# Moving one sequence's layer norm from the first FFN into the state-space stage

**Profiler page.** The page is one execution under the profiler, slowest core; times in us unless marked ns, Lnnn a source line. Parts: engine busy times, 40 slices in busy tenths (PEclk is TensorE's granted clock), DMA queues, the critical chain, the costliest instruction groups (busy, mean ns, idle before and its releaser), DMA issues. The chain is left out here.

```text
span 729.8 us, 13032 instructions
## 1 busy us (share of the span) xinstructions
PE 706.8 (97%) x3800; PEld 575.4 (79%) x3800; DVE 626.0 (86%) x1503; ACT 573.8 (79%) x1095; POOL 239.2 (33%) x389
## 2 busy tenths in 40 slices
PE   5899999999999999999999999999999999999998
PEld 3688778788788877777888888888778887887886
DVE  3578887999999989967689899899869989998996
ACT  3676677988988899767787787787678889888885
POOL 2346455000003200015767767767740000510000
PEclk9999999999999999999999999999999999999999
DMA  9000012655455455400000000000045465655751
GB/s 270 8 2 3 5 37 63 228 187 179 171 181 187 171 173 181 145 0 2 1 1 1 4 3 1 9 4 1 32 171 210 174 200 189 200 190 171 224 196 54
DMA packets 29380, 77.19 MB, mean 106 GB/s; under 512 B 4899, under 2 KB 9726, under 8 KB 29310
## 3 DMA queue, kind: packets, MB, share of 16 engines
q1 hardware_dynamic: 29156, 76.36, 30.9%
q10 hardware_dynamic: 154, 0.00, 0.0%
HBM read 73.73 MB, written 2.62 MB: 105 GB/s over the span
## 5 line engine op out<-in xcount | busy, mean ns | idle before, releaser
L709 ACT ACTIVATE s_ring<-ps,b1T 128x512 f32<-128x512 f32 x256 | 171.5, 688 | 35.0 <-PE ps L1686 33.8
L1165 DVE SCALAR_TENSOR_TENSOR s_ring<-s_ring,top_col,r_all 128x1024 f32<-128x1024 f32 x128 | 165.5, 1293 | 18.9 <-ACT s_ring L709 18.2
L1177 DVE TENSOR_TENSOR s_lo<-s_ring,s_hi 128x1024 fp32r<-128x1024 f32 x126 | 153.8, 1220 | 3.8 <-ACT s_hi L715 3.8
L715 ACT ACTIVATE s_hi<-s_ring 128x1024 fp32r<-128x1024 f32 x128 | 135.1, 1055 | 8.5 <-DVE s_ring L1165 7.5
L1684 PE MATMUL ps<-ffn_hi,w_hi 128*128 128x512 f32 x256 | 103.3, 404 | 0.0
L1660 PE MATMUL ps<-s_hi,w_hi 128*128 128x512 f32 x256 | 101.6, 397 | 1.4 <-DVE s_lo L1177 1.2
L1662 PE MATMUL ps<-s_hi,w_lo 128*128 128x512 f32 x256 | 101.2, 395 | 0.0
L1686 PE MATMUL ps<-ffn_hi,w_lo 128*128 128x512 f32 x256 | 101.1, 395 | 0.0
L1685 PE MATMUL ps<-ffn_lo,w_hi 128*128 128x512 f32 x256 | 101.1, 395 | 0.0
L1661 PE MATMUL ps<-s_lo,w_hi 128*128 128x512 f32 x256 | 100.8, 394 | 0.0
L525 POOL TENSOR_TENSOR ramp<-upto,dt_a 128x512 f32<-128x512 f32 x32 | 33.0, 1043 | 84.1 <-PE ps L1662 72.7
(11 more groups left out here) (263 smaller groups left out, 1547.4 us busy)
## 6 DMA issues: line engine op xcount, KB each, us to landing
r_all<-route_dram SPq DMA_DIRECT2D x128, 512.0 KB, 4.0
out_dram<-X SPq DMA_DIRECT2D x7, 256.0 KB, 4.5
X<-in_L_attn_a_x_dram SPq DMA_DIRECT2D x1, 1536.0 KB, 10.0
rows_f<-route_dram SPq DMA_DIRECT2D x48, 32.0 KB, 2.9
w_rows<-in_L_ffn_mlp_w_dram SPq DMA_DIRECT2D x1, 1024.0 KB, 6.4
route_dram<-route_cols SPq DMA_DIRECT2D x64, 8.0 KB, 1.5
X<-in_L_attn_a_x_dram SPq DMA_DIRECT2D x2, 256.0 KB, 3.0
ssm_rows<-in_L_attn_b_W_in_dram SPq DMA_DIRECT2D x1, 384.0 KB
```

The lines of the kernel that those rows point to most:

```text
L709: eng.activation(s_ring[q % NR][:, e % 2, :], bank(e % 4), ACT.Silu, bias=b1T[:, e:e + 1], scale=ALPHA).then_inc(F["act"], 1)
L715: eng.activation(s_hi[q % NR][:, :, :], s_ring[q % NR][:, :, :], ACT.Copy).then_inc(F["hi"], 1)
L1165: eng.scalar_tensor_tensor(out=s_ring[q % NR][:, :, :], in0=s_ring[q % NR][:, :, :], scalar=top_col[:, 0:1], in1=r_all[q % NR][:, :, :], o ...
L1177: eng.tensor_tensor(s_lo[q % NR][:, :, :], s_ring[q % NR][:, :, :], s_hi[q % NR][:, :, :].bitcast(F32), ALU.subtract).then_inc(F["lo"], 1)
```

**Timings so far.**

| what | value |
|---|---|
| median of 3 runs | 733.94 us |
| the profiled execution's own time | 731.54 us |
| its span | 729.8 us |
| TensorE matmul busy | 706.8 us (97%), 3800 instructions |
| VectorE busy | 626.0 us (86%) |
| ScalarE busy | 573.8 us (79%) |
| GpSimd busy | 239.2 us (33%) |
| granted TensorE clock | full in all 40 slices |
| GpSimd power of the norm, L505 (`ln_rs<-ln_ve,mhalf`) | 8 times, median 1014 ns |
| GpSimd add ahead of it, L503 (`ln_ve<-ln_mv,eps`) | 8 times, median 201 ns |

**Computes.**

```python
x = L0_attn_a_x                                   # (8, 512, 128) float32
x = x + attn_a(_layernorm(x))
x = x + ffn(_layernorm(x))                        # F1: 16 experts, top 4 routed, all computed
x = x + attn_b(_layernorm(x))                     # the state-space stage
x = x + ffn(_layernorm(x))                        # F2

def _layernorm(x, axis=-1, eps=1e-05):
    m = jnp.mean(x, axis=axis, keepdims=True)
    v = jnp.var(x, axis=axis, keepdims=True)
    return (x - m) / jnp.sqrt(v + eps)

def attn_b(u):                                    # state-space block, per sequence
    zxbcdt = einsum('bld,ed->ble', u, W_in)       # z, xBC, dt
    dt = softplus(dt + dt_bias)
    xBC = silu(conv4(xBC))
    # recurrence over time, gate by silu(z), RMS norm
    return einsum('ble,de->bld', g, W_out)
```

**Modification.** The stats and the normalisation of sequence 1 leave the hook of F1 on VectorE (they stood at pairs (4, 6) and (7, 4)), and `ssm_norm(1)` leaves its place after F1's last router work on GpSimd. All three go to step 0 of the state-space stage, where the condition `i >= 1` becomes `i >= 0`. There `ssm_stats(1)` is VectorE's first work after the last sum of F1; `ssm_xn(1)` follows `cb_out(0, 0)` and comes ahead of `grams(0, odd, 0)`. On ScalarE `dt_exp(0)` goes one pair earlier, from (6, 3) to (6, 2).

```diff
@@ GpSimd, after_first
                 router_chain(R, NB - 1)
                 router_stash(R, NB - 1)
-                if F is F1:
-                    ssm_norm(1)
@@ GpSimd, state-space step
-                if first and i >= 1:
+                if first and i >= 0:
                     ssm_norm(i + 1)
@@ ScalarE, late_router
-                elif F is F1 and (b, q) == (6, 3):
+                elif F is F1 and (b, q) == (6, 2):
                     dt_exp(0)
@@ VectorE, late_router
-                elif F is F1 and (b, q) == (4, 6):
-                    ssm_stats(1)
-                elif F is F1 and (b, q) == (7, 4):
-                    ssm_xn(1)
```

**Outcome.** New time over old: 1.0062, so slower.

The changed kernel takes 737.75 us (736.94 to 739.01), against 733.94 us (731.54 to 734.85), each a median of 5 executions: 3.8 us more, ratio 1.0062 with the 95% interval [1.0044, 1.0082]. The profiled execution has a span of 735.7 us against 729.8.

What follows compares the result with a forecast made beforehand. TensorE was taken to set F1's pace with gapless matmuls. Step 0's 3.3 us delay, less a 1.58 us wait, left about 1.6 us, 1.4 net: 733.94 + 1.4 = 735.3 us, range 732.5 to 738.0.

Steps and rivals of the forecast that it cites:

- F1 gives nothing back: In F1, taking stats and normalisation off VectorE gains nothing, at most 0.5 us, since TensorE waited for its split only once.
- The earlier dt_exp costs nothing: In F1, dt_exp one pair earlier on ScalarE, which has room on either side, changes the time by nothing.
- The chain is exposed and costs about 1.6 us: In step 0, stats, power and normalisation delay TensorE's transposition by 3.3 us; the 1.58 us xb_tok wait leaves about 1.6 us.
- Some of it comes back later, 0.2 us: Later in step 0, where TensorE is not gapless, part of the 1.6 us is regained, leaving 1.4 us net.
- normalising takes 1.11 us: In step 0, VectorE's normalisation of sequence 1 takes 1.11 us, as in F1, ending at about 331.1 us.
- The strongest way to the other side: In step 0, VectorE's order passes the delay to u_low, convolution taps and later chunks: 4 us or more, 738 us.

**Why the prediction was right about the place and wrong about the size.**

The main cause: sequence 1's layer norm begins only when F1's last sum is done, and TensorE, which takes its work in order, stands before the transposition of sequence 1 for 5.0 us until stats on VectorE, the power on GpSimd and the normalisation on VectorE have run one after the other. In the profiled executions the time between TensorE's skip product of chunk 0 (the last matmul before that wait) and the first projection of sequence 1 grew from 7.77 to 12.86 us, by 5.09, and the span by 5.9 us; 0.65 of the rest is a longer wait of TensorE's first matmul for an input. The forecast was 735.3 us, 1.4 us more than before; measured were 737.75 us, 3.8 us more (ratio 1.0062 [1.0044, 1.0082]). The range to 738.0 us held it, but it lies just past half a per cent, where I had given a chance of 0.14. The step that failed is the price of the chain in the state-space stage: the normalisation was put at 1.11 us and took 2.99, and the lower clock that the wait brought was not in the sum at all.

- **F1 gives nothing back: held, up to its bound of 0.5 us.** From TensorE's first matmul to the skip product it took 321.65 us before and 321.85 after, and 321.7 to 323.0 us in the profiles of the variants. Those differ by up to 0.95 us in their first 45 us already, long before the changed place. Counted from TensorE's 1301st matmul (at 247 us) to the skip product it was 80.31 us before, 80.47 in the changed kernel, 80.42 in the three variants with the whole norm in the state-space stage, and 80.85 and 80.88 in the two that kept the stats in F1. The last two have a wait of 0.5 us for VectorE's split near 266 us. The kernel before had its one wait of that kind near 302 us, so one profile each does not tell whether moving the stats removed it.
- **The earlier dt_exp costs nothing, since ScalarE has room on either side: the time held, the reason did not.** In all six kernels with it TensorE waits 1.00 us in F1, and in the kernel before it doesn't. The exponential (0.22 us) and its table load (1.28 us) now stand ahead of ScalarE's copy of the finished sum out of PSUM, and TensorE's next sum waits for that copy. Its matmuls were 1.24 us later there in the changed kernel than before, and by 305 us only 0.2 us of that was left; among what was caught up is the wait of 0.5 us at 302 us, which the kernel before had and this one hasn't. That the loss was caught up was luck. Alone the earlier exponential gave 733.30 us against 732.89, ratio 1.0004 [0.9990, 1.0018].
- **The chain is exposed and costs about 1.6 us, since a wait of 1.58 us for xb_tok swallows half: held.** With GpSimd's work held back and TensorE's wait filled with spare matmuls, the transposition came 3.82 us after the skip product, where the forecast had it 3.8 us after (331.1 - 327.28), and the whole stretch was 1.52 us longer than before. With only the normalisation and dt_exp moved, and stats and power left in F1, the time was that of before (733.16 against 732.89 us, ratio 0.9998): it is the order of three dependent steps that costs, not VectorE's busy time.
- **Some of it comes back later, 0.2 us: missed, none came.** From the first projection of sequence 1 to the end the profiled executions took 394.75 us before (729.8 - 335.05) and 394.71 after (735.7 - 340.99).
- **The term "normalising takes 1.11 us": mis-sized, it took 2.99 us.** I took the duration from a place where GpSimd was idle. In step 0 the first xw and two ramps of GpSimd run beside it, and the first three of VectorE's operations came to their end only with GpSimd's: the four took 733, 1076, 1077 and 334 ns in place of 343 each. With GpSimd made to wait for the normalisation the four took 1.12 us and TensorE's wait fell from 4.98 to 3.11 us. With the clock full in both, the hold is worth 1.86 us. The trace of the kernel before had a sign of it: a gram product of VectorE took 0.69 us with GpSimd idle and 1.46 us beside the ramps. The Trainium skill, page "SBUF — State Buffer", section "Who interferes with whom", states this rule: a tensor_scalar of VectorE in a two-port mode and a GpSimd instruction share one port pair, and the one that comes second is blocked until the first has ended. The second and third durations agree with it. Which mode VectorE was in no row shows, and at the first one the order can't be told: by the records VectorE began at 330.79 us and GpSimd at 330.82, and it was VectorE that took longer.
- **The clock: a term that the sum lacked.** I read the cost of a wait as its length. But the granted clock fell from 2.4 to 1.2 GHz at about 331.4 us, with TensorE idle since 328.8, and stayed there until just past 338 us, 4.4 us into the work. With spare matmuls in the wait and the chain unchanged it stayed full and the stretch was 1.71 us shorter; the kernel took 735.81 us (ratio 1.0036). The Trainium skill, "TensorE: Matmul & The Clock Gate", section "HAM oscillation — how this bites in real kernels", tells of such falls after a wait for data; the drop in the 5.0 us wait agrees with it.
- **The sum:** 1.52 (chain) + 1.86 (GpSimd's hold) + 1.71 (clock) = 5.09 us in the profiles. Each term is the step from one kernel to the next, so that they add up is no proof, and the split between the last two depends on the order. With the low clock left in, holding GpSimd shortened the stretch by only 1.02 us, and keeping the clock up after that by 2.55 (11.84 - 9.29).
- **3.8 us by the medians, 5.09 in the profiles:** the kernel before also loses clock in some of its executions. Of the 29 in the later comparison 11 had a mean clock of 0.998 or less and a median of 733.69 us, the other 18 had 732.57. The changed kernel had 0.994 or 0.995 in all eight executions, and its 737.75 us are 5.2 us above those 18, though the two were timed in different comparisons. The profile of before (731.54 us, clock 1.00) was one of the undisturbed. Where the others lose it wasn't seen.
- **The strongest way to the other side** named a delay that grows to 4 us or more because VectorE's order passes it on to the chunks behind. The size nearly came, the mechanism didn't: behind the transposition the delay grew only while the clock was low, and nothing later in the stage added to it.

**What to carry to other kernels.**

A chain of small operations over two engines can be hidden only while the engine that waits for it has other work; here stats and power left early, as a pair, and only the last link moved cost nothing that could be measured. Take a moved operation's duration for the neighbours that it will have: a VectorE tensor_scalar beside GpSimd's long operations took up to three times as long, and here one more wait on GpSimd made the kernel faster (ratio to the kernel before 1.0033 in place of 1.0062). Moving an operation one place forward is not free because its engine has idle time: look at what it now stands ahead of, and who waits for that (here 1.5 us of table load and exponential ahead of a copy made TensorE wait 1.0 us). When a new wait of TensorE is several microseconds long, count the work behind it at the lower clock too, and read the clock of several executions, not of one profile.

**What the runs showed of the hardware that was not expected.**

- The clock is lost in one execution of a kernel and not in another. With only the normalisation in the state-space stage, the profiled execution ran at 0.50 from inside 330 to 332 us to about 338, although TensorE's waits there were 0.51 and 0.84 us, and took 735.17 us; six of its ten executions had a mean clock of 0.999 or more (median 733.10 us). The changed kernel lost clock in all eight (0.994 or 0.995), and the kernel with the wait filled in none of its eight (0.999 or more).
- Spare matmuls steadied the time: 735.42 to 736.06 us over eight executions, where the kernel before spread from 730.92 to 734.86 us in the same comparison.
- Holding GpSimd made its first xw longer in turn, 1.00 us in place of 0.62: it now ran beside a gram product of VectorE that reads two inputs from SBUF. That this is the cause is argued from the overlap and was not tested.
